# Gated cross-attention and expert layer: laying out the row maxima on VectorE, with a new order for the first stage

### What does this kernel compute?

```python
# x: (32, 56, 128), ctx: (32, 1500, 96), 16 heads of 8
q = layernorm(x) @ Wq + bq
k = ctx @ Wk + bk
v = ctx @ Wv + bv
a = softmax(q_heads @ k_heads.T * 8 ** -0.5)          # over 1500 keys
x = x + tanh(g_xattn) * ((a @ v_heads) @ Wo + bo)
g = softmax(layernorm(x) @ Wg + bg)                    # 8 experts, the top 2 kept, renormalised
h = gelu(layernorm(x) @ W1[e] + b1[e])                 # 128 -> 512
x = x + tanh(g_ffn) * sum_e(g[e] * (h @ W2[e] + b2[e]))
```

### What was edited?

- The multiplication that turns the maxima (`row_job`, its PSUM bank and its identity `ident_r`) is gone. `spread_maxima` now transposes blocks of 32 by 32 on VectorE and places the four parts of the rows by four masked products, directly behind the last maximum of the half batch.
- The three value jobs of batch 1 leave the front for steps 1, 4 and 8 of batch 0. The copy of `xnT` goes from ScalarE to VectorE. The first heads are spread in two pieces (3 and 5 of 8).
- The rows of ones for the context and the first keys are written by memsets instead of coming by DMA (context) or from VectorE (keys). The first key rows are sent as soon as their rounded part is there, the low part later. `later`, used by the gates, is loaded behind them, and its tanh comes at unit 13.
- All tables of steps have new entries.

```diff
@@ -87,26 +90,29 @@
-             ("max", 0, 11), ("key", 1, 2), ("max", 0, 12), ("value", 1, 0), ("value", 1, 1), ("row", 0, 0),
-             ("max", 0, 13), ("value", 1, 2), ("max", 0, 14)]
+             ("max", 0, 11), ("key", 1, 2), ("max", 0, 12), ("max", 0, 13), ("max", 0, 14)]
     FRONT_BANKS = {("key", 0, 0): "pv", ("key", 0, 1): "second", ("key", 0, 2): "third", ("value", 0, 0): "misc",
                    ("value", 0, 1): "pv", ("value", 0, 2): "third", ("key", 1, 0): "first",
-                   ("key", 1, 1): "second", ("key", 1, 2): "pv", ("value", 1, 0): "first",
-                   ("value", 1, 1): "second", ("row", 0, 0): "misc", ("value", 1, 2): "pv"}
+                   ("key", 1, 1): "second", ("key", 1, 2): "misc"}
+    TANH_UNIT = 13
     FRONT_MAXES = 15
 
-    NEXT = tuple(range(5, 17)) + (17, 18, 19, 21, 22, 23)
-    MAX_STEPS = {0: (0, 1, 2, 3, 4, 5) + tuple(range(6, 20)) + (21, 22, 23), 1: (0, 1, 2, 3) + NEXT,
-                 2: (0, 1, 2) + NEXT, 3: (0, 1, 2)}
-    ROW_STEPS = {(0, 1): (0, 8), (1, 0): (0, 20), (1, 1): (1, 6), (2, 0): (1, 20), (2, 1): (2, 6),
-                 (3, 0): (2, 20), (3, 1): (3, 6)}
-    KEY_STEPS = {0: (11, 14, 18), 1: (9, 13, 17)}
-    VALUE_STEPS = {1: (2, 5, 24), 2: (11, 15, 24)}
-    ACC_STEP, HEADS_STEP, PROJECT_STEP, TOKENS_STEP = 3, 8, 12, 23
-    LOGITS_STEP, GATES_STEP, BIAS_STEP = 3, 18, 20
-    HIDDEN_STEPS = (7, 9, 11, 14, 17, 20, 23)
+    MAX_STEPS = {0: (1, 3, 3, 4, 5, 5, 7, 7, 8, 9, 9, 10, 13, 14, 16, 17, 18, 18, 22, 22, 23), 1: (0, 0, 3, 3, 4, 4,
+                 5, 6, 8, 9, 9, 11, 11, 11, 13, 15, 15, 16, 17, 19, 19, 23, 23), 2: (0, 0, 3, 3, 3, 4, 6, 7, 8, 9, 10,
+                 11, 13, 14, 15, 16, 16, 19, 20, 22, 22, 23), 3: (2, 3, 4)}
+    KEY_STEPS = {0: (15, 20, 23), 1: (9, 16, 21)}
+    VALUE_STEPS = {0: (1, 4, 8), 1: (3, 6, 28), 2: (6, 15, 19)}
+    ACC_STEP = 1
+    HEADS_STEP = 8
+    PROJECT_STEP = 11
+    TOKENS_STEP = 22
+    LOGITS_STEP = 1
+    GATES_STEP = 18
+    BIAS_STEP = 21
+    HIDDEN_STEPS = (6, 7, 10, 15, 19, 21, 23)
     EARLY = len(HIDDEN_STEPS)
-    CTX_STEPS = (6, 9, 12)
+    CTX_STEPS = {0: (5, 13, 18), 1: (2, 5, 9)}
+    ACC_COPY_STEP = 0
@@ -175,8 +181,8 @@
-        neg_max = sb("neg_max", [P, 2, MH + P], F32R)
-        ident_r = sb("ident_r", [P, P], F32R)
+        neg_max = sb("neg_max", [P, 2, TB])
+        turned = sb("turned", [P, 2, TB])
@@ -409,14 +408,10 @@
-            def load_ctx_ones(k):
-
-                sp.dma_start(ctxT[k][KD:CR], ctxT_in[k][KD:CR].rearrange("c (t p) -> c t p", p=KP)
-                             ).then_inc(ctx_ones_loaded, 16)
-
-            def copy_key_rows(b, g, tiles, copied):
-
-                for n, part in enumerate((key_h[b % 2], key_l[b % 2], key_h[b % 2])):
+            def copy_key_rows(b, g, tiles, terms, copied):
+
+                for n in terms:
+                    part = (key_h if n != 1 else key_l)[b % 2]
@@ -436,24 +435,29 @@
-                if g == 0:
-                    for k in range(2):
-                        load_ctx_ones(k)
+            load_ctx(1)
+            sp.wait_ge(first_h_ready, 1)
+            for quad in range(QUADS // 2):
+                copy_key_rows(0, quad, slice(0, GT), (0, 2), k_part_copied[0])
+            sp.wait_ge(k_l_ready, 1)
+            for quad in range(QUADS // 2):
+                copy_key_rows(0, quad, slice(0, GT), (1,), k_part_copied[0])
+            sp.wait_ge(first_h_ready, NG)
+            for quad in range(QUADS // 2):
+                copy_key_rows(0, quad, slice(GT, KT), (0, 2), k_part_copied[1])
+            for quad in range(QUADS // 2, QUADS):
+                copy_key_rows(0, quad, slice(0, KT), (0, 2), k_copied[0][1])
+            sp.wait_ge(k_l_ready, NG)
+            for quad in range(QUADS // 2):
+                copy_key_rows(0, quad, slice(GT, KT), (1,), k_part_copied[1])
+            for quad in range(QUADS // 2, QUADS):
+                copy_key_rows(0, quad, slice(0, KT), (1,), k_copied[0][1])
+            sp.wait_ge(first_ones_ready, 2)
+            repeat_ones(0, 2)
             sp.dma_start(later[:], later_in).then_inc(later_loaded, 16)
-            load_ctx(1)
-
-            sp.wait_ge(first_ones_ready, 2)
-            for k, first in ((0, 2), (1, 0), (1, 2)):
-                sp.dma_start(keys[SR:KS, k, first:first + 2].bitcast(F32), keys[SR:KS, 0, 0:2].bitcast(F32)
-                             ).then_inc(ones_copied, 16)
-
-            for g, tiles in ((0, slice(0, GT)), (NG - 1, slice(GT, KT))):
-                sp.wait_ge(k_l_ready, g + 1)
-                for quad in range(QUADS // 2):
-                    copy_key_rows(0, quad, tiles, k_part_copied[g > 0])
             load_ctx(2)
-            for quad in range(QUADS // 2, QUADS):
-                copy_key_rows(0, quad, slice(0, KT), k_copied[0][1])
+            for first in (0, 2):
+                repeat_ones(1, first)
@@ -550,16 +554,30 @@
+            def ctx_ones(k):
+                nc.gpsimd.memset(ctxT[k][KD:CR], 1.0).then_inc(ctx_ones_ready, 1)
+
+            def first_key_ones(g):
+                nc.gpsimd.memset(keys[SR:KS, 0, g].bitcast(F32), 1.0).then_inc(first_ones_ready, 1)
+
             nc.gpsimd.memset(warm, 0.0).then_inc(warm_ready, 1)
             nc.gpsimd.memset(minus_half[:], -0.5).then_inc(consts_ready, 1)
             nc.gpsimd.memset(ln_eps_c[:], LN_EPS).then_inc(consts_ready, 1)
             nc.gpsimd.memset(euler[:], EULER).then_inc(consts_ready, 1)
             nc.gpsimd.memset(zero[:], 0.0).then_inc(consts_ready, 1)
             nc.gpsimd.memset(select.bitcast(F32), 0.0).then_inc(select_zeros_ready, 1)
+            pool.wait_ge(consts_ready, 4)
+            pool.wait_ge(select_zeros_ready, 1)
+            for g in range(2):
+                first_key_ones(g)
+            pool.wait_ge(first_ones_ready, 2)
+            root(0, slice(0, TILES))
             for k in range(2):
                 value_ones(k)
-            pool.wait_ge(consts_ready, 4)
-            root(0, slice(0, TILES))
+            pool.wait_ge(val_ones_ready, 2)
+            pool.wait_ge(ln_rstd[0], 1)
+            ctx_ones(1)
+            pool.wait_ge(ctx_ones_ready, 2)
@@ -666,10 +684,7 @@
-            nc.scalar.activation(ident_r[:], ident, ACT.Copy).then_inc(ident_r_ready, 1)
             key_job(0, 0)
-            act.wait_ge(xn_transposed, 1)
-            nc.scalar.activation(xnT[:], misc_ps[:, 0:TOK], ACT.Copy).then_inc(xnT_copied, 1)
@@ -681,22 +696,22 @@
-            act.wait_ge(later_loaded, 16)
-            nc.scalar.activation(gate_tanh[:], gate_in, ACT.Tanh).then_inc(tanh_ready, 1)
-
             for u, (b, t, n) in enumerate(units):
                 step = u % STEPS
+                if u == TANH_UNIT:
+                    act.wait_ge(later_loaded, 16)
+                    nc.scalar.activation(gate_tanh[:], gate_in, ACT.Tanh).then_inc(tanh_ready, 1)
                 act.wait_ge(scored, u + 1)
                 if u >= LAG:
 
                     act.wait_ge(pv_done, u - LAG + 1)
                 nc.scalar.activation(prob_of(u), scores_ps[0:KP, u % BANKS, 0:HALF], ACT.Exp, scale=SCALE
                                      ).then_inc(exp_done, 1)
-                if b + 2 < B and step in CTX_STEPS:
-                    round_ctx(b + 2, CTX_STEPS.index(step))
+                if b + 2 < B and step in CTX_STEPS[b]:
+                    round_ctx(b + 2, CTX_STEPS[b].index(step))
                 for job in jobs_after(u):
                     do(job)
-                if step == 0 and b > 0:
+                if step == ACC_COPY_STEP and b > 0:
@@ -748,32 +763,34 @@
+                blocks = end - first
                 dve.wait_ge(max_reduced, NM * b + (FIRST_MAXES, NM)[n])
                 if b:
-                    dve.wait_ge(max_transposed, 2 * b + n - 1)
+                    dve.wait_ge(maxima_turned, 2 * b + n - 1)
                 elif n == 0:
                     dve.wait_ge(neg_zeros_ready, 1)
-                nc.vector.tensor_reduce(neg_max[:, n, 0:end - first], part_max[:, first:end], AX_X, ALU.max, negate=True
+                nc.vector.tensor_reduce(neg_max[:, n, 0:blocks], part_max[:, first:end], AX_X, ALU.max, negate=True
                                         ).then_inc(neg_max_ready, 1)
-
-            def place_row(b, n):
-
-                first, end = ((0, MH), (MH, MT))[n]
-                dve.wait_ge(max_transposed, 2 * b + n + 1)
+                dve.wait_ge(neg_max_ready, 2 * b + n + 1)
+                if b:
+                    dve.wait_ge(rows_placed, 2 * b + n - 1)
+                nc.vector.transpose(turned[:, n], neg_max[:, n]).then_inc(maxima_turned, 1)
+                dve.wait_ge(maxima_turned, 2 * b + n + 1)
                 if b >= 2:
                     dve.wait_ge(scored, units_of(b - 2))
-                nc.vector.tensor_tensor(
-                    q_quad[b % 2][SR:KS].rearrange("p g n -> p (g n)")[:, first * P:end * P]
-                    .rearrange("p (m r) -> p m r", r=P),
```

(90 more changed lines are left out.)

### What does the profiler show before the change?

The page is one execution under the profiler, slowest core; times in us unless marked ns, Lnnn a source line. Parts: engine busy times, 40 slices in busy tenths (PEclk is TensorE's granted clock), DMA queues, the critical chain, the costliest instruction groups (busy, mean ns, idle before and its releaser), DMA issues.

```text
span 132.8 us, 3730 instructions; the slowest of 8 cores (131.9 to 132.8 us)
## 1 busy us (share of the span) xinstructions
PE 127.4 (96%) x1478; PEld 108.8 (82%) x1478; DVE 87.5 (66%) x195; ACT 79.4 (60%) x167; POOL 55.7 (42%) x74
## 2 busy tenths in 40 slices
PE   6988999998999999999999999999999999999992
PEld 3245958887888988888898898789998999999992
DVE  5615995989678748685597598775823456576432
ACT  3266455877759597786495566584664890348200
POOL 5228979978976915999910020004000002400000
PEclk9999999999999999999999999999999999999999
DMA  3894588999993599700999589991000000000000
GB/s 97 181 275 78 111 193 184 204 233 228 240 229 87 121 203 224 155 2 5 193 215 213 132 231 264 283 391 56 5 0 5 0 0 0 7 17 0 0 5 17
DMA packets 5278, 16.88 MB, mean 127 GB/s; under 512 B 1198, under 2 KB 2398, under 8 KB 5248
## 3 DMA queue, kind: packets, MB, share of 16 engines
q1 hardware_dynamic: 4972, 16.36, 52.1%
q10 hardware_dynamic: 288, 0.27, 0.7%
HBM read 7.15 MB, written 0.11 MB: 55 GB/s over the span
## 4 chain that ended last, share of the span: by engine, by line
PE 89%; DMA 3%; DVE 3%; ACT 1%; SPq 1%; issue 1%
PE prep_ps L1029 16%; PE scores_ps L1085 16%; PE pv_ps L1098 15%; PE prep_ps L1184 11%; PE prep_ps L1168 6%; PE scores_ps L1168 6%; PE misc_ps L1049 5%; DMA ctx_gelu<-ctxT_dram 3%; PE scores_ps L1049 2%; PE misc_ps L1038 2%; PE pv_ps L1002 2%; DVE part_max L744 1%; PE pv_ps L1049 1%; PE scores_ps L1002 1%; PE misc_ps L1008 1%; PE misc_ps L1011 1%
## 5 line engine op out<-in xcount | busy, mean ns | idle before, releaser
L744 DVE TENSOR_REDUCE part_max<-prep_ps 128x1 f32<-128x500 f32 x84 | 52.5, 672 | 13.7 <-PE prep_ps L1029 13.2
L693 ACT ACTIVATE prob_all<-scores_ps 125x448 f32<-125x448 f32 x96 | 46.4, 552 | 14.8 <-PE scores_ps L1085 14.4
L1029 PE MATMUL prep_ps<-key_h,q_h 128*128 128x500 f32 x84 | 35.5, 432 | 0.9 <-DVE part_max L744 0.5
L1085 PE MATMUL scores_ps<-q_quad,keys 100*125 100x224 f32 x192 | 36.3, 280 | 0.0
L1085 PEld LDWEIGHTS scores_ps<-q_quad,keys 100*125 100x125 f32 x192 | 32.7, 187 | 3.9 <-issue 0.5
L1098 PE MATMUL pv_ps<-prob_all,val_gelu 125*17 125x112 f32 x768 | 21.5, 260 | 0.0
L1029 PEld LDWEIGHTS prep_ps<-key_h,q_h 128*128 128x128 f32 x84 | 15.7, 190 | 4.8 <-issue 2.2
L1098 PEld LDWEIGHTS pv_ps<-prob_all,val_gelu 125*17 125x17 f32 x768 | 17.5, 97 | 1.8
L539 POOL TENSOR_TENSOR key_l<-key_full,key_h 128x500 fp32r<-128x500 f32 x12 | 15.0, 1257 | 3.3 <-ACT key_full L631 2.6
L476 POOL TENSOR_TENSOR var_eps<-mean_var,ln_eps_c 112x1 f32<-112x1 f32 (+1 forms) x3 | 0.6, 192 | 33.6 <-DVE mean_var L734 33.6
L527 POOL TENSOR_TENSOR key_h<-key_full,zero 128x500 fp32r<-128x500 f32 x9 | 9.2, 1019 | 3.0 <-ACT key_full L631 2.9
(11 more groups left out here) (120 smaller groups left out, 164.9 us busy)
## 6 DMA issues: line engine op xcount, KB each, us to landing
keys<-key_h SPq DMA_DIRECT2D x28, 187.5 KB, 4.3
w<-W_dram SPq DMA_DIRECT2D x8, 512.0 KB, 11.1
keys<-key_l SPq DMA_DIRECT2D x14, 187.5 KB, 4.3
ctx_gelu<-ctxT_dram SPq DMA_DIRECT2D x3, 562.5 KB, 7.1
ctx_gelu<-ctxT_dram SPq DMA_DIRECT2D x3, 187.5 KB, 4.7
keys<-key_h SPq DMA_DIRECT2D x4, 125.0 KB, 2.4
keys<-key_h SPq DMA_DIRECT2D x4, 62.5 KB, 3.6
keys<-key_l SPq DMA_DIRECT2D x2, 125.0 KB, 2.5
```

The lines of the kernel that those rows point to most:

```text
L693: nc.scalar.activation(prob_of(u), scores_ps[0:KP, u % BANKS, 0:HALF], ACT.Exp, scale=SCALE).then_inc(exp_done, 1)
L744: nc.vector.reduce_max(part_max[:, m, g:g + 1], max_bank(b, i)[:, 0:CK], AX_X).then_inc(max_reduced, 1)
L1029: mm(max_bank(b, i)[:, 0:CK], q_h[b % 2][:].rearrange("p h q -> p (h q)")[:, m * P:(m + 1) * P], key_h[b % 2][:, GT * g:GT * g + GT], star ...
L1085: last = mm(scores_ps[0:KP, u % BANKS, (g % 2) * QN:(g % 2 + 1) * QN], keys[0:KS, b % 2, g, t], q_quad[b % 2][0:KS, g], start=True, stop=True)
```

### What were the times without the change?

| what | value |
|---|---|
| time before, median of 3 runs | 135.51 us (134.49 to 136.05) |
| span of the profiled execution, slowest of 8 cores | 132.8 us (131.9 to 132.8) |
| granted TensorE clock, mean of the cores | 0.999 to 1.000 |
| PE busy | 127.4 us, 96% |
| PE weight loads (PEld) busy | 108.8 us, 82% |
| DVE (VectorE) busy | 87.5 us, 66% |
| ACT (ScalarE) busy | 79.4 us, 60% |
| POOL (GpSimd) busy | 55.7 us, 42% |
| chain that ended last | PE 89%, DMA 3%, DVE 3%, ACT 1% |

### What did the forecast say?

The prediction took TensorE to bound the kernel and subtracted 1.9 us for eight removed multiplications and 0.6 us for the front: 135.5 - 1.9 - 0.6 = 133.0 us, range 131.2 to 135.2.

### Did it help?

The edit cost 6.9% of the run time.

The changed kernel takes 144.62 us (median of 4, 144.24 to 145.18) against 135.34 us before (134.49 to 136.05): a ratio of 1.069, 95% interval 1.063 to 1.075. It is slower by 9.3 us, where 133.0 us was forecast.

What follows compares the result with a forecast made beforehand.

Steps and rivals of the forecast that it cites:

- TensorE bounds the kernel: From 12 us on TensorE's matmul row is busy nearly all the time; only removed TensorE work or closed idling saves time.
- Eight multiplications taken out: Multiplications laying the maxima out as rows cost 0.24 us each on the chain of waits; removing eight saves 1.9 us.
- The four small products that replace one large one: Row layout on VectorE: transposes and four small products take 1.0 to 1.2 us a group, about 4 us more in all.
- VectorE has room for it on average: VectorE can take about 4 us more on average, but not in the front, where 15 maxima of 0.67 us queue.
- The worst case that was named: Back-to-back maxima and longer placement idle TensorE 2.6 us, doubled maxima add bank waits: 136.3 us; slower had chance 0.08.
- The front: Before scoring: xnT at about 8.0 us, scoring near 20.5 instead of 23.86 us; net gain 0.3 to 0.8 us.
- finer placing in later batches: Finer placing of the jobs in the later batches may give or take half a microsecond.

### Why was the prediction wrong?

The main cause of the measured outcome is the place of one operand. The change laid the row maxima out with products that read two SBUF tensors, and such a product did not end until the running GpSimd instruction was over. In the changed kernel 32 products of 4 x 96 to 4 x 128 elements took 18.2 us, and 8.7 us with one input in PSUM; single ones took up to 1.34 us instead of 0.30. With the transposed maxima moved to a PSUM bank, and TensorE kept from writing that bank until they are placed, the slowdown of the changed kernel fell from 1.069 to 1.015. The kernel before, with its own schedule and only the row layout changed, took 142.57 us (1.055) with the maxima in SBUF and 133.63 us (0.991) with them in PSUM. The Trainium skill, "SBUF — State Buffer", section "SBUF: two separate sides", says that VectorE instructions with two SBUF inputs and GpSimd instructions that read SBUF exclude each other for the whole instruction; the traces agree, with products of up to 1.34 us out of SBUF and of 0.30 us at most out of PSUM, next to the same GpSimd work.

Point by point:

- That TensorE bounds the kernel: right. It idled 6.1 us in two stretches, and the time grew by that and by the lower clock that followed.
- Eight multiplications taken out are worth 1.9 us: borne out in direction. The kernel before, with only the row layout changed and the maxima in PSUM, took 133.63 us against 134.96 us before, 1.3 us less.
- The four small products that replace one large one were put at 1.0 to 1.2 us a group: the step that failed. It is right where nothing holds them (1.07 to 1.20 us for four products in the traces out of PSUM, 1.18 us in the changed kernel where GpSimd idles), but beside a busy GpSimd the group took 3.84 us in the front and 3.78 us at the end of batch 0. GpSimd's busy time stood in the profile of before (11.02 of 12 us in the front, the last engine column of the stretch 12 to 24 us), and the old product's inputs, PSUM and SBUF, stood in its name. The prediction counted engines and not operands. It put the added VectorE work at about 4 us; VectorE's busy time rose by 16.1 us (87.5 to 103.6), and by 5.1 us in the kernel before with only the row layout changed and the maxima in PSUM.
- That VectorE has room for it on average: it did have room (66% busy before). The room did not help, since rows for the next units hang on the last product: TensorE stood for 3.8 us before the first score and 2.4 us before batch 1.
- The prediction has no term for the granted clock, which was 1.00 before. Behind each of the two stops of the slowest core it was 0.50 (1.2 GHz and not 2.4), and I estimate from the busy time in the stretches of lower clock that this cost some 5.8 us in all, about as much as the idling. The worst case that was named, 136.3 us, had idling in it but no clock.
- The front: xnT was forecast at about 8.0 us and came at 8.47 us. VectorE's two normalisations took 1.84 us and ended at 7.97 us, 0.09 us after GpSimd's memset of the ones. The timeline of the slowest core of the kernel after, VectorE and then GpSimd:

```profile
6.13 1.84 DVE L753 TENSOR_SCALAR xn<-x_nat,mean_var,rstd 112x128 f32<-112x128 f32 x2 [1.16 <-POOL rstd L483]
8.47 0.39 DVE L920 COPY xnT<-misc_ps 128x224 f32<-128x224 f32 x1 [0.50 <-PE misc_ps L1205]
```

```profile
6.54 1.34 POOL L558 MEMSET ctx_gelu<- 1x1500 f32 x1
```

  The same two timelines of another core of the same run:

```profile
5.82 0.60 DVE L753 TENSOR_SCALAR xn<-x_nat,mean_var,rstd 112x128 f32<-112x128 f32 x2 [1.32 <-POOL rstd L483]
```

```profile
6.23 1.48 POOL L558 MEMSET ctx_gelu<- 1x1500 f32 x1
```

  The memset starts 0.41 us after the pair on both cores. On two of the eight cores the pair takes 0.60 us and the memset 1.48 us, on the other six the pair takes 1.84 us and the memset 1.34 us; in the kernel before, with no memset there, the pair takes 0.60 us on all. So the two instructions hold each other up, now one and now the other; what decides which is not shown. Scoring was forecast to start at 20.5 us and started at 24.76 us; with the maxima in PSUM it started at 21.31 us, so most of the lateness is the held products.
- That finer placing in later batches may give or take half a microsecond: too small, as far as the runs tell. With the maxima in PSUM in both, the new front, tables and DMA order were 2.0 points (2.7 us) worse than the old ones, counted after one repair: the context of batch 2 was issued at 21.4 us instead of 18.6 us but wanted a step earlier. With that step put back from 5 to 10, ScalarE's wait fell from 5.1 to 0.5 us; a gain in time was not resolved (1.015 to 1.011). In what is left TensorE waits 3.9 us for the products to free their bank, against 0.8 us in the old schedule, so part or all of it may be the bank; no run separates this.

### What carries over to other kernels?

When an operation moves to VectorE, look at where both of its inputs lie and at what GpSimd does at that moment: in this kernel a small instruction with two SBUF inputs ended only after the GpSimd instruction beside it (up to 1.34 us instead of 0.29), and where GpSimd had no gap a string of them cost one such wait each. Transposing into PSUM avoided it. In a bank that the key and value jobs wait for, the waits cost more than the move saved (1.069 became 1.097, and 1.055 became 1.114); in the bank just reduced from, they were small in the old schedule (0.8 us) and 3.9 us with the new tables. On a kernel that keeps TensorE full, price a stop of a few microseconds with the clock that follows it, not with the idling alone.

### What did the runs show of the hardware?

- VectorE products with both inputs in SBUF took 250 to 1341 ns for 4 x 128 elements or fewer, and all 15 that took over 0.4 us ended 0.11 to 0.15 us after a GpSimd instruction's end; with one input in PSUM 249 to 297 ns, beside the same GpSimd instructions of 0.6 to 1.3 us.
- Two VectorE `tensor_scalar` of 112 x 128 elements with one SBUF tensor each, met by a GpSimd memset of 1 x 1500 elements 0.41 us after their start: on six cores they took 1.84 us and the memset 1.34 us, on the other two 0.60 us and 1.48 us. Without a memset there they took 0.60 us.
- A VectorE transpose of 128 x 32 elements in blocks of 32 by 32 took 211 ns into SBUF and 227 ns into PSUM.
- Around the end of a TensorE stop of 3.8 us the granted clock fell to 0.50 (1.2 GHz) on all eight cores; around that of a stop of 2.4 us it did so on seven of eight.
